# Attention products in plain fp32, tile 1 in banks of its own, and routed weights loaded in whole slices

### What is the reference?

```python
x = x + attn(layernorm(x))          # D = 256, 16 heads of 16
x = x + ffn(layernorm(x))

# attn: the softmax is over the heads of one token
qkv = (n @ W_qkv).reshape(b, s, 3, 16, 16)
scores = einsum('bshd,bsHd->bshH', q, k) / sqrt(16)
attn = einsum('bshH,bsHd->bshd', softmax(scores), v).reshape(b, s, 256) @ W_out + b_out

# ffn: 16 experts of 176, top 2 of 4 groups, top 4 experts; a shared expert of 352
g = silu(n @ W1.T) * (n @ W3.T) * combine      # all experts are computed
y = g @ W2
z = silu(n @ Ws1.T) * (n @ Ws3.T) @ Ws2.T
x = x + y + z
```

### What was edited?

The weights of the attention (q, k, v and output) are no longer split; they get a tile of their own, and their products are plain fp32 matmuls. Norm 1 is centred ahead of the product, and its scale is applied when ScalarE copies q, k and v out of PSUM. The residual of tiles 0 and 1 is added by an identity matmul. Tile 1 has PSUM banks of its own (those of the experts and of y), and the transposed q, k, v have two buffers. The shared weights are three loads, and the routed weights are eleven loads of 768 KB, one for each slice, with three loads on their way at a time; splits still go by pieces of 512 columns. VectorE splits no weights. The lists of all engines are reordered: attention of tiles 2 and 3 comes behind the start of the routed slices.

```diff
-AT_QK = 0
-AT_V = AT_QK + KD * 2 * D
-AT_WO = AT_V + KD * D
-AT_S1 = AT_WO + KD * D
+ATT = KD * D
+AT_S1 = 0
 AT_S3 = AT_S1 + KD * (SH + E)
 AT_S2 = AT_S3 + KD * SH
 AT_ROUTED = AT_S2 + len(SHARED_CHUNKS) * D
@@ -62,9 +60,13 @@
 
 
 PIECE = 512
-PIECE_AT = [AT_QK, AT_QK + PIECE, AT_V, AT_WO, AT_S1, AT_S3, AT_S2] + list(range(AT_ROUTED, WCOLS, PIECE)) + [WCOLS]
+PIECE_AT = [AT_S1, AT_S3, AT_S2] + list(range(AT_ROUTED, WCOLS, PIECE)) + [WCOLS]
 PIECES = len(PIECE_AT) - 1
-AHEAD = 4
+
+
+LOAD_AT = [AT_S1, AT_S3, AT_S2] + list(range(AT_ROUTED, WCOLS, SLICE)) + [WCOLS]
+LOADS = len(LOAD_AT) - 1
+AHEAD = 3
...
-LO_ON_VECTOR = {0, 1}
+LO_ON_VECTOR = set()
+RESIDUAL_ON_TENSOR = 2
...
+        w_att = sb("w_att", [P, 4 * ATT])
...
-        qkvt = work[:, 3 * BANK:6 * BANK].rearrange("p (s t h) -> p s t h", s=3, h=HEADS)
+        qkvt_of = [work[:, (3 + 3 * i) * BANK:(6 + 3 * i) * BANK].rearrange("p (s t h) -> p s t h", s=3, h=HEADS) for i in range(2)]
...
-        qk_ps_at = [scores[:, :D], scores[:, BANK:BANK + D]]
-        v_ps_at = scores[:, D:BANK]
-        ops, pa = ps("ops"), ps("pa")
-        hb, y = [ps(f"hb{i}") for i in range(3)], ps("y")
+        ops, pa, y = ps("ops"), ps("pa"), ps("y")
+        hb_all = ps("hb", 3)
+        hb = [hb_all[:, i * BANK:(i + 1) * BANK] for i in range(3)]
+
+        scores_of = [scores[:], hb_all[:, BANK:], scores[:], scores[:]]
+        in_scores = [scores[:, :D], scores[:, BANK:BANK + D], scores[:, D:BANK]]
+        qkv_ps = [in_scores, [bank[:, :D] for bank in hb], in_scores, in_scores]
 
         y_at = [y[:, :D], y[:, D:], scores[:, :D], scores[:, BANK:BANK + D]]
 
-        sig, wsel, rden = pa[:, D:D + E], pa[:, D + E:D + 2 * E], ops[:, :HEADS]
+        n1t_at = [ops[:, t % 2 * D:t % 2 * D + D] for t in range(TILES)]
+        att_ps = [ops, y, ops, ops]
+        at_t, x1_at, n2t_at = ops[:, :D], ops[:, D:], ops[:, :D]
+        sig, wsel = pa[:, D:D + E], pa[:, D + E:D + 2 * E]
...
         def _(sp):
-            def load(k):
-
-                if k >= AHEAD:
-                    sp.wait_ge(load_in[k % AHEAD], 16 * (k // AHEAD))
-                sp.dma_start(loaded[k][:], weights[:, piece_cols(k)]).then_inc(load_in[k % AHEAD], 16)
+            def load(n):
+
+                if n >= AHEAD:
+                    sp.wait_ge(load_in[n % AHEAD], 16 * (n // AHEAD))
+                if n < 4:
+                    to, first = w_att[:, n * ATT:(n + 1) * ATT], n * ATT
+                else:
+                    to, first = loaded[n - 4][:], 4 * ATT + LOAD_AT[n - 4]
+                sp.dma_start(to, weights[:, first:first + to.shape[1]]).then_inc(load_in[n % AHEAD], 16)
...
+            for n in range(3, 7):
+                load(n)
             sp.dma_start(xs_all[:, 2 * D:].rearrange("p (t d) -> p t d", d=D),
                          x_v[2:].rearrange("t p d -> p t d")).then_inc(x_in[2], 16)
-            for k in range(3, PIECES):
-                load(k)
+            for n in range(7, LOADS + 4):
+                load(n)
...
             def qk_out(t, s):
+                act.wait_ge(n_rstd[0], t + 1)
                 act.wait_ge(qk_ps, 2 * t + s + 1)
 
                 at_least(act, qkt_done, 2 * t + s - 1)
                 if t == 0:
                     act.wait_ge(masked, s + 1)
-                copy(qkv[:, s, :, :HD], qk_ps_at[s].rearrange("p (h d) -> p h d", d=HD),
-                     ACT.Copy).then_inc(qk_sb, 1)
+                copy(qkv[:, s, :, :HD], qkv_ps[t][s].rearrange("p (h d) -> p h d", d=HD),
+                     ACT.Copy, scale=rstd[:, t:t + 1]).then_inc(qk_sb, 1)
 
             def values_out(t):
+                act.wait_ge(n_rstd[0], t + 1)
...
-            split_piece(0)
-            n1_hi(0)
-            split_piece(1)
-            split_piece(2)
+            n1_out(0)
             qk_out(0, 0)
             qk_out(0, 1)
             values_out(0)
+            n1_out(1)
+            bias_out()
+            split_piece(0)
+            split_piece(1)
+            split_piece(2)
             split_piece(3)
+            qk_out(1, 0)
             split_piece(4)
             split_piece(5)
+            softmax_exp(0, 0)
+            qk_out(1, 1)
             values_grouped(0)
-            n1_hi(1)
+            softmax_exp(0, 1)
+            values_out(1)
             split_piece(6)
-            softmax_exp(0, 0)
-            n1_hi(2)
-            qk_out(1, 0)
             split_piece(7)
-            qk_out(1, 1)
-            softmax_exp(0, 1)
-            bias_out()
-            values_out(1)
-            n1_hi(3)
             split_piece(8)
             split_piece(9)
             split_piece(10)
+            at_out(0)
+            values_grouped(1)
             split_piece(11)
-            att_hi(0)
+            softmax_exp(1, 0)
+            x1_out(0)
             split_piece(12)
+            softmax_exp(1, 1)
+            n2_hi(0)
             split_piece(13)
             split_piece(14)
+            router_exp(0)
+            at_out(1)
+            silu(0)
             split_piece(15)
-            softmax_exp(1, 0)
-            values_grouped(1)
-            x1_out(0)
+            x1_out(1)
             split_piece(16)
-            qk_out(2, 0)
+            g_split(0)
+            n2_hi(1)
             split_piece(17)
-            n2_hi(0)
-            qk_out(2, 1)
-            softmax_exp(1, 1)
-            router_exp(0)
-            silu(0)
-            values_out(2)
-            split_piece(18)
-            split_piece(19)
+            n1_out(2)
             spread_out(0)
-            att_hi(1)
-            values_grouped(2)
-            split_piece(20)
-            qk_out(3, 0)
-            split_piece(21)
...
+            def centred(t):
+                dve.wait_ge(n_mv[0], t + 1)
+
+                at_least(dve, n_ps[0], t - 1)
+                vec.tensor_scalar(xn[t % 2][:], xs[t], mv[:, t, 0:1], None, ALU.subtract).then_inc(n_out[0], 1)
...
+            def plain(to, left, n, stop=True):
+
+                for k in range(KD):
+                    last = mm(to, left[:, k * P:(k + 1) * P], w_att[:, n * ATT + k * D:n * ATT + (k + 1) * D],
+                              start=k == 0, stop=stop and k == KD - 1, skip_group_check=True)
+                return last
...
             def qk(t, s):
-                at_least(pe, shifted, 2 * t - 1 + s if t else 0)
-                product(qk_ps_at[s], tokens(nt[t % 2]), weight(AT_QK, 2 * D, s * D, D), n_hi[0], n_lo[0], t + 1,
-                        0 if t else PIECES_QK).then_inc(qk_ps, 1)
+                at_least(pe, shifted, 4 * t - 7 + s if t >= 2 else 0)
+                pe.wait_ge(n1_sb, t + 1)
+                if t == 0:
+                    wait_load(pe, s)
+                if t == 1 and s == 0:
+                    pe.wait_ge(bias_done, 1)
+                plain(qkv_ps[t][s], nt[t % 2], s).then_inc(qk_ps, 1)
 
             def values(t):
-                pe.wait_ge(qk_sb, 2 * t + 1)
...
             def projection(t):
-                pe.wait_ge(at_lo, t + 1)
-                product(pa[:, :D], tokens(at), weight(AT_WO, D, 0, D), pieces=0 if t else PIECES_ATT).then_inc(proj_ps, 1)
+                pe.wait_ge(at_sb, t + 1)
+                if t == 0:
+                    wait_load(pe, 3)
+                last = plain(x1_at, at, 3, stop=t >= RESIDUAL_ON_TENSOR)
+                if t < RESIDUAL_ON_TENSOR:
+                    pe.wait_ge(xb_done, t + 1)
+                    last = mm(x1_at, ident[:], xs[t], start=False, stop=True, skip_group_check=True)
+                last.then_inc(proj_ps, 1)
...
             pe.wait_ge(consts, 3)
+            for n in range(4):
+                filler(n)
             n1_transposed(0)
             qk(0, 0)
             qk(0, 1)
+            n1_transposed(1)
             values(0)
-            filler(0)
+            bias_spread()
             dots(0)
-            n1_transposed(1)
+            qk(1, 0)
+            qk(1, 1)
             v_grouped(0)
+            values(1)
             filler(1)
-            filler(0)
-            qk(1, 0)
-            bias_spread()
-            n1_transposed(2)
-            filler(1)
-            qk(1, 1)
-            values(1)
             attended(0, 0)
-            n1_transposed(3)
             attended(0, 1)
-            filler(0)
             dots(1)
             att_transposed(0)
+            v_grouped(1)
+            projection(0)
+            attended(1, 0)
             filler(1)
-            filler(0)
+            n2_transposed(0)
+            attended(1, 1)
             filler(1)
-            projection(0)
-            v_grouped(1)
+            up(0, 0)
+            att_transposed(1)
+            projection(1)
+            up(0, 1)
+            g_transposed(0)
+            n2_transposed(1)
+            down(0)
+            n1_transposed(2)
+            up(1, 0)
+            comb_spread(0)
+            up(1, 1)
+            up(2, 0)
             qk(2, 0)
+            g_transposed(1)
+            n1_transposed(3)
             qk(2, 1)
```

(315 more changed lines are left out.)

272 lines of the change are left out of this document (107 added, 165 removed).

### Where does the old version spend its time?

How to read it: one execution, slowest core, us unless ns; L and a number is a source line. 1 busy time by engine, 2 the same in 40 slices (tenths; PEclk the granted TensorE clock), 3 DMA queues, 4 the chain that set the end, 5 groups by cost and what they waited for, 6 DMA issues and landing times.

```text
span 168.3 us, 3729 instructions; the slowest of 8 cores (167.0 to 168.3 us)
## 1 busy us (share of the span) xinstructions
PE 148.8 (88%) x1444; PEld 139.6 (83%) x1444; DVE 95.2 (57%) x236; ACT 81.1 (48%) x154; POOL 86.6 (51%) x84
## 2 busy tenths in 40 slices
PE   0398979788899999999999998769989999999983
PEld 0286858577799999999999997659989999999972
DVE  6588979989874463273584438637254141424242
ACT  3347867775589545144255579138123222222130
POOL 5142097896692899984999850010333414141330
PEclk9999999999999999999999999999999999999999
DMA  6899999879885000000000000000010000000001
GB/s 88 236 297 226 235 215 198 213 133 261 223 221 172 0 2 4 0 4 0 2 4 0 0 4 0 0 0 4 0 62 2 4 0 0 4 0 0 0 4 62
DMA packets 6899, 12.12 MB, mean 72 GB/s; under 512 B 737, under 2 KB 1762, under 8 KB 6882
## 3 DMA queue, kind: packets, MB, share of 16 engines
q1 hardware_dynamic: 6882, 11.88, 28.5%
HBM read 11.36 MB, written 0.52 MB: 71 GB/s over the span
## 4 chain that ended last, share of the span: by engine, by line
PE 75%; DVE 10%; ACT 4%; DMA 3%; issue 3%; POOL 2%; SPq 0%; DVEq 0%; POOLq 0%; ACTq 0%
PE hb L1144 35%; PE scores L1186 9%; PE y L1186 8%; PE hb L998 4%; PE scores L998 4%; DMA loaded<-weights 3%; PE scores L1069 3%; PE pa L998 2%; PE pa L1027 2%; PE ops L1091 1%; PE hb L1044 1%; PE y L1170 1%; PE scores L1170 1%; POOL rstd L478 1%; DVE xm L628 1%
## 5 line engine op out<-in xcount | busy, mean ns | idle before, releaser
L1144 PE MATMUL hb<-xt,w_hi 128*128 128x256 f32 x352 | 56.6, 283 | 0.0
L490 POOL TENSOR_TENSOR g<-g,spread 128x512 f32<-128x512 f32 x22 | 28.3, 1286 | 47.5 <-ACT g L309 34.1
L472 POOL TENSOR_TENSOR w_lo<-loaded,w_hi 128x512 fp32r<-128x512 f32 (+3 forms) x38 | 49.4, 1326 | 0.0
L1144 PEld LDWEIGHTS hb<-xt,w_hi 128*128 128x128 f32 x352 | 47.9, 189 | 0.0
L1144 PE MATMUL hb<-xt,w_lo 128*128 128x256 f32 x176 | 35.1, 281 | 0.0
L768 DVE TENSOR_TENSOR g_lo<-hb,g_hi 128x512 fp32r<-128x512 f32 (+1 forms) x26 | 17.4, 669 | 26.2 <-ACT g_hi L319 26.2
L762 DVE TENSOR_TENSOR hb<-hb,g 128x512 f32<-128x512 f32 x22 | 15.4, 699 | 26.9 <-POOL g L490 26.7
L319 ACT ACTIVATE g_hi<-hb 128x512 fp32r<-128x512 f32 (+1 forms) x26 | 15.1, 581 | 30.0 <-PE scores L1186 12.9
L1144 PEld LDWEIGHTS hb<-xt,w_lo 128*128 128x128 f32 x176 | 27.1, 189 | 0.0
L309 ACT ACTIVATE g<-hb 128x512 f32<-128x512 f32 (+1 forms) x26 | 15.0, 576 | 25.1 <-PE hb L1144 22.3
L229 ACT ACTIVATE w_hi<-loaded 128x512 fp32r<-128x512 f32 (+3 forms) x40 | 24.1, 640 | 4.7 <-DMA loaded<-weights 4.6
(11 more groups left out here) (123 smaller groups left out, 237.5 us busy)
## 6 DMA issues: line engine op xcount, KB each, us to landing
loaded<-weights SPq DMA_DIRECT2D x37, 256.0 KB, 4.7
loaded<-weights SPq DMA_DIRECT2D x1, 384.0 KB, 5.1
loaded<-weights SPq DMA_DIRECT2D x1, 368.0 KB, 6.4
loaded<-weights SPq DMA_DIRECT2D x1, 352.0 KB, 5.7
xs<-x SPq DMA_DIRECT2D x2, 128.0 KB, 4.0
xs<-x SPq DMA_DIRECT2D x1, 256.0 KB, 6.4
out<-xs SPq DMA_DIRECT2D x1, 256.0 KB, 2.2
out<-xs SPq DMA_DIRECT2D x2, 128.0 KB, 1.8
```

The costliest lines, as they stand in the source:

```text
L472: tt(w_lo[:, piece_cols(k)], loaded[k][:], w_hi[:, piece_cols(k)].bitcast(F32), ALU.subtract).then_inc(piece_lo_p, 1)
L490: tt(g[:], g[:], spread[UNITS[k][1]][:].rearrange("p q t -> p (q t)"), ALU.mult).then_inc(scaled_done, 1)
L1144: last = mm(bank[:, q * PT:(q + 1) * PT], w[:, first:first + P], xt[p][:, part, k2, :], start=w is w_hi and part == 0 and k2 == 0, stop=w ...
```

### How long did it take before?

| | before |
|---|---|
| time, median of 3 runs | 171.23 us (171.1 to 171.28) |
| profiled execution: time; span of its slowest core | 170.58 us; 168.3 us |
| TensorE matmul busy (PE) | 148.8 us, 88% |
| PE busy from 0 to 50 us; from 100 to 120 us | 37.7 us; 16.9 us |
| VectorE (DVE) busy | 95.2 us, 57% |
| ScalarE (ACT) busy | 81.1 us, 48% |
| GpSimd (POOL) busy | 86.6 us, 51% |
| read from HBM | 11.36 MB, all landed before 55 us |
| granted TensorE clock | 1.00 in every window from 0 us on |

### What did the forecast say?

TensorE's work plus its gaps was taken as the bound, busy 148.8 of 168.3 us. From 171.2 us, 0.5 us lost at the routed start and 2 us won from gaps gave 169.7 us, 8 times in 10 between 166.4 and 173.2 us.

### Faster or slower?

Run time went up by 0.94%.

The changed kernel takes 172.83 us (median of 7 runs, 171.91 to 173.09) against 171.2 us for the kernel before (7 runs, 170.26 to 171.88). The ratio is 1.0094, with a 95% interval of 1.0053 to 1.0134: slower by just under 1%.

A forecast was written before the change was run, and what follows sets the result against it.

The forecast's parts named there:

- A plain product takes 0.86 us against 0.72 us for three split ones, and the end is set by TensorE's work.: On TensorE, a plain product needs 0.86 us against 0.72 us for six split matmuls; sixteen plain products add 2.3 us.
- The work that moves behind the first routed product, and the gaps won around 100 us, are worth 8 us against 2 us.: Tiles 2 and 3 move some 8 us of TensorE work behind that start; closing gaps wins about 2 us.
- The first product of the routed experts starts at 42 us.: Start of the routed experts on TensorE: 49.53 us before, break-even about 41.5 us, expected 42 us, so 0.5 us lost.
- two removed fillers at their 0.86 us of work: On TensorE, two fillers fewer take 0.86 us off, against 0.86 us added by two residual matmuls.
- The path of tile 0 is shorter, as its first product no longer waits for a split.: At the start of tile 0, the first product no longer waits for the 0.64 us split of its weights.
- ScalarE's copies for tiles 0 and 1 stand behind splits of slices that land only whole.: ScalarE works in order, so these copies hold the routed start to 42 us; in the slower case 45 us, total 174.7 us.

### Why was the prediction wrong?

The forecast was 169.7 us, 1.5 us faster; the kernel is 1.6 us slower. **The main cause is TensorE's clock.** The change took out the fillers of the first stage together with the work that lay between them. Of nine fillers in that stage three were left; four more stand ahead of the first product. Around a gap of 1.6 to 3.4 us at 20 us, which small attention products follow, the granted clock falls from 1.00 to 0.50 on seven of eight cores, and on the slowest it stays there until 37 us. With five fillers put back around that gap the clock stayed at 1.00 from 15 to 40 us on all cores, and the ratio to the kernel before went from 1.0094 to 0.9967, a matter of 2.2 us. Conversely, the kernel before without four of its nine fillers lost its clock in that stage on six of eight cores and took 1.0236 times its time.

Point by point:

- *A plain product takes 0.86 us against 0.72 us for three split ones, and the end is set by TensorE's work.* Right: plain products took 0.86 us at the full clock.
- *The work that moves behind the first routed product, and the gaps won around 100 us, are worth 8 us against 2 us.* The sum was nearly right. The stretch from that product to the end grew from 118.8 to 124.1 us, by 5.4 us where 6 were forecast. TensorE's work in it grew from 111.5 to 119.1 us, by 7.6 us, and the busy time between 100 and 120 us rose from 16.9 to 19.0 us, so 2.1 us of gaps closed.
- *The first product of the routed experts starts at 42 us.* This is the step that failed. It started at 43.05 us on the core that kept its clock and at 47.07 us on the slowest core. The sum priced all matmuls of the first stage at the full clock and two removed fillers at their 0.86 us of work; what the fillers were for was in no term. The stretch behind is the same on both cores, and both start the first attention product (softmax weights times values) at 22.0 to 22.3 us, so the 4.0 us between them arise in between, where the granted clock is 1.00 on one and 0.50 for 14 us on the other. The clock is not all of the miss: with the five fillers and the clock at 1.00 the slowest core still started that product at 44.0 us, 2 us behind the forecast.
- *The path of tile 0 is shorter, as its first product no longer waits for a split.* That wait went, but another came: VectorE now takes the statistics of tile 1 before it centres tile 0, and waits for the load of tile 1 (3.55 us of idle time on the slowest core). The first product started at 8.7 to 10.0 us, against 7.4 to 8.0 us before, and the first attention product at 22.0 to 23.2 us, against 19.8 to 20.5 us before. The late first product was not what set the time: with the norm of tile 0 put first it started at 6.25 us, yet the first attention product at 21.6 to 22.6 us, and the ratio was 1.016.
- *ScalarE's copies for tiles 0 and 1 stand behind splits of slices that land only whole.* Right, and it feeds the gap. In the changed kernel ScalarE waits 0.7 to 2.2 us for the first slice on seven cores and not at all on the slowest; with the early start ScalarE waited 3.1 us there, and TensorE 6.4 us for it. With those copies put ahead too, the wait moved to the next copy (3.0 us) and the ratio was 0.9999. Whole slices as such did not make the outcome: with the five fillers, and the loads back in pieces, the ratio was 0.9954.

What the change is worth at a steady clock is small. With the fillers its ratio is 0.9967, and the interval reaches 1.0003. On the slowest core of each, the first routed product then starts 5.5 us earlier (44.0 against 49.5 us), and the 5.4 us that the stretch behind it grew use that up.

What stays open is what decides which cores fall. Core 0 kept its clock with a gap of 1.9 us, and core 7, with 1.6 us, lost it for longest. The Trainium skill, page "TensorE: Matmul & The Clock Gate", section "Part 1: The HAM clock gate", describes the monitor as free-running, so that its phase against a kernel differs from run to run; the spread over the cores fits that, but no run here isolates it. Open as well is whether loads in pieces alone, without the five fillers, would have kept the clock: they take away the 0.7 to 2.2 us that ScalarE waits for the first slice on seven cores, but the slowest core fell without such a wait.

### What carries over to other kernels?

A filler is to be priced by the clock that it keeps, not by its own 0.43 us: a change that removes work or fillers from a sparse stage needs new ones in the new gaps, where they now are. Read the spans and clocks of all cores before anything else; a core whose clock stayed up shows roughly what the change is worth without the fall (167.2 us here; with the five fillers the cores took 166.3 to 168.1 us). And when an early wait is shortened on one engine, look at which in-order list the next step stands in, and behind which load: here the wait was found again at two later copies.

### What did the runs show of the hardware?

- The clock fell around a gap of only 1.6 us on one core, and a gap of 1.9 us on another did not do it; behind the gap came small products of 64 columns. With fillers ahead of the gap it did not fall at gaps of up to 1.4 us. Once down, it stayed down for about 7 to 14 us, although matmuls were busy for 12.45 of 14 us on the core where it lasted longest.
- In the first 12 us the recorded clock does not tell the rate. Eight instructions of 256 columns took 3.78 us on a core recorded at 1.00 and 3.44 us on one recorded at 0.50; at the full clock eight of the same shape took 1.99 us. Where the norm of tile 0 came first, so that they ran right behind the four fillers of the start and not behind 2 us or more of standing still, they took 1.99 to 2.59 us. The Trainium skill, page "TensorE: Matmul & The Clock Gate", section "Seeing it yourself", warns that these records have been unreliable and asks for a cross-check; this case agrees.
- Loads of 768 KB, three on their way, moved 312 GB/s from 15 to 40 us on the slowest core of the execution, with all eight cores loading, where loads of 256 KB, four on their way, moved 205 GB/s in the kernel before and 234 GB/s in the changed kernel with its loads in pieces; the weights were in by about 42 us instead of 53 us. The Trainium skill, page "DMA: Bandwidth & Descriptors", section "Bandwidth", advises transfers of 1 MiB or more, and the trace agrees in direction. The time did not follow: with the five fillers the ratio was 0.9967 with whole slices and 0.9954 with pieces.
